# A third slot in the buffer of input batches ahead of the transposes

**Profile.** One profiled execution on the slowest core, in us unless ns is written; L12 is line 12 of the kernel. 1 busy time (PEld: TensorE's weight loads), 2 busy tenths in 40 slices (PEclk: granted clock), 3 DMA queues, 4 the chain that ended last, 5 costly groups with the idle time before them and its releaser, 6 DMA issues. The chain is left out here.

```text
span 1055.0 us, 11399 instructions; the slowest of 8 cores (1042.9 to 1055.0 us)
## 1 busy us (share of the span) xinstructions
PE 600.6 (57%) x2834; PEld 226.6 (21%) x2834; DVE 314.5 (30%) x735; ACT 262.7 (25%) x720; POOL 96.9 (9%) x101
## 2 busy tenths in 40 slices
PE   0077556613556675556666665554238677677682
PEld 0032222201112221122222221111113232232230
DVE  0021112101332322333323223233161735608305
ACT  0010001501333332332323223331003131240322
POOL 2000000100000000000000000000034306033030
PEclk9997788655666666666676666666569889897886
DMA  9934532797333333323333333324220040130101
GB/s 118 138 71 90 105 61 45 102 183 144 75 63 68 70 74 62 78 67 68 67 77 66 70 70 74 73 63 70 57 50 1 20 110 1 60 71 21 60 1 80
DMA packets 178142, 75.05 MB, mean 71 GB/s; under 512 B 165920, under 2 KB 166048, under 8 KB 178080
## 3 DMA queue, kind: packets, MB, share of 16 engines
q1 hardware_dynamic: 165248, 48.37, 23.1%
q0 software_dynamic: 12832, 25.96, 13.3%
HBM read 43.01 MB, written 8.39 MB: 49 GB/s over the span
## 5 line engine op out<-in xcount | busy, mean ns | idle before, releaser
L502 ACT ACTIVATE p<-psc,konst 128x384 bf16<-128x384 f32 x272 | 155.5, 576 | 350.3 <-PE psc L490 339.5
L570 PE MATMUL po<-pt,vt 128*64 128x128 bf16 x408 | 62.8, 287 | 183.4 <-DMA pt<-p16n 183.2
L484 PE MATMUL psc<-maskq,ident 128*128 128x384 bf16 x272 | 104.9, 422 | 35.7 <-ACT p L502 31.0
L607 PE MATMUL pwo<-w16o,ao 128*128 128x512 bf16 x272 | 100.9, 538 | 22.5 <-DVE ao L590 22.5
L867 PE MATMUL pr<-w16r,xr 128*128 128x512 bf16 x256 | 69.1, 434 | 59.3 <-DVE xk L845 32.5
L590 DVE CAST ao<-po 128x512 bf16<-128x512 f32 x34 | 23.5, 692 | 241.4 <-PE po L575 241.4
L930 PE MATMUL pr<-w16vf,kact 128*128 128x512 bf16 x256 | 68.4, 435 | 33.0 <-DVE g L944 20.0
L570 PEld LDWEIGHTS po<-pt,vt 128*64 128x64 bf16 x408 | 35.8, 141 | 218.4 <-issue 218.4
L296 PE MATMUL paP<-xfm,w16k 128*128 128x512 bf16 x40 | 17.4, 614 | 97.0 <-DMA xfm<-x16t 97.0
L529 DVE TENSOR_SCALAR p16n<-p,rall 128x384 bf16<-128x384 bf16 x272 | 65.4, 310 | 0.1
L575 PE MATMUL po<-pt,vt 128*64 128x128 bf16 x408 | 64.3, 290 | 0.0
(11 more groups left out here) (68 smaller groups left out, 561.9 us busy)
## 6 DMA issues: line engine op xcount, KB each, us to landing
x<-xpad POOLq DMA_DIRECT2D x17, 512.0 KB, 4.0
out<-out SPq DMA_DIRECT2D x16, 512.0 KB, 2.6
x16t<-xpad POOLq DMA_DIRECT2D x5, 1024.0 KB, 9.1
pt<-p16n SPq DMA_TRANSPOSE x136, 2.8
w16q<-wq POOLq DMA_DIRECT2D x1, 2048.0 KB, 32.8
w16o<-wo POOLq DMA_DIRECT2D x1, 2048.0 KB, 18.8
w16r<-wr POOLq DMA_DIRECT2D x1, 2048.0 KB, 31.0
w16kf<-wkf POOLq DMA_DIRECT2D x1, 2048.0 KB, 43.5
```

Of the source, the lines that this page charges most:

```text
L484: e.matmul(psc[:, HH % 3, 0:WIN], ident[:, :], maskq[:, :], start=True, stop=False)
L502: e.activation(p16[:, tau % 2, h, :], psc[:, H % 3, 0:WIN], AF.Exp, bias=konst[:, 0:1], accum_out=sall[:, h:h + 1]).then_inc(bEX.sem, 1)
L570: last = e.matmul(po[0:64, slot * 128:(slot + 1) * 128], lhs, pt16[:, slot_a, c * 128:(c + 1) * 128], start=(c == 0), stop=(c == 2), tile_ ...
L607: e.matmul(pwo[:, nh * 512:(nh + 1) * 512], ao16[:, tau % 2, kc, :], w16o[:, kc, nh * 512:(nh + 1) * 512], start=(kc == 0), stop=False)
```

**Timings so far.**

| what | value |
|---|---|
| time, median of 2 runs | 1055.55 us (1053.29 to 1057.82) |
| the profiled execution's own time | 1056.58 us |
| its span on the slowest core (core 6) | 1055.0 us |
| spans of the 8 cores | 1042.9 to 1055.0 us |
| TensorE busy | 600.6 us, 57% |
| VectorE, ScalarE, GpSimd busy | 314.5, 262.7, 96.9 us |
| TensorE waits at the head of the projection groups for the transposes into `xfm` | 97.0 us in 5 waits |
| GpSimd waits for the transposes before it issues a batch | 109.1 us in 3 waits |

**Reference program.**

```python
q = (x @ Wq + bq); k = (x @ Wk + bk); v = (x @ Wv + bv)      # 16, 2 and 2 heads of 64
scores = einsum('bgrsd,bgswd->bgrsw', qg, k_win)             # window of 256 around each token
out = einsum('bgrsw,bgswd->bgrsd', softmax(scores), v_win)
x = layernorm(x + (out @ Wo + bo))
xr = mu_r * x + (1 - mu_r) * x_prev;  xk = mu_k * x + (1 - mu_k) * x_prev
r = sigmoid(xr @ W_r.T);  k = xk @ W_k.T
x = layernorm(x + r * (square(relu(k)) @ W_v.T))
```

**Patch.**

`x16t` gets three slots in place of two. At the head of group g the kernel now also asks for batch g + 2, and the load that overwrites a slot waits for the group three back. So batches 0, 1 and 2 are issued one after the other at the start without a wait; batch 3 waits for the transposes of group 0, and batch 4 for those of group 1.

```diff
-        nc.sbuf_tensor("x16t", [128, 2, 4, D], BF16) as x16t,
+        nc.sbuf_tensor("x16t", [128, 3, 4, D], BF16) as x16t,
...
                 e.dma_start(
-                    x16t[:, b % 2, 0:rows // 128, :],
+                    x16t[:, b % 3, 0:rows // 128, :],
                     xpad.ap()[512 * b:512 * b + rows, :].rearrange(
                         "(a p) n -> p a n", p=128)).then_inc(ch.sem, 16)
...
             load_xbatch(g)
             load_xbatch(g + 1)
+            load_xbatch(g + 2)
...
-                slot = (m // 4) % 2
+                slot = (m // 4) % 3
...
-            xb_war[g + 2] = tuple(grp_tr)
+            xb_war[g + 3] = tuple(grp_tr)
```

**Outcome.** The kernel now needs 0.67% more time.

The kernel after takes 1064.26 us (median of 28 runs, 1062.16 to 1077.53), against 1057.53 us for the kernel before (27 runs). The ratio is 1.0067, with a 95% interval of 1.0051 to 1.0083: the change costs 7.1 us (5.4 to 8.8), which is within 2% but clear of the noise. The ratio, and the 7.1 us worked out from it, compare only executions without the chip's second, slower state; the medians and ranges are of all executions, so the two medians lie 6.7 us apart.

What follows compares the result with a forecast made beforehand. The prediction took TensorE's wait for the first six transposes as what the change lengthens, later stages moving with it: 0 saved, 4 us lost, 1055.5 + 4 = 1059.5 us, range 1053 to 1068 us.

Steps and rivals of the forecast that it cites:

- the step that carries it: Projection stage: batch 2's load, issued early, shares the DMA engines with the first six transposes, delaying the first matmul 4 us.
- had slack before: Projection stage: batch 2's load lands near 65 us, its first reader starts at 75.91 us, some 10 us of slack.
- its early issue saves nothing: Projection stage: a third slot takes nothing from TensorE's 10.75 us idle between groups; expected saving 0.
- it runs into the first six transposes: Projection stage: the new load moves its data from about 48 to 57 us, with the DMA engines already full.
- The term that was mis-sized: First matmul's delay: half of the new load's about 9 us, 4 us by estimate, from sharing engines with transposes.
- three or four of the six transposes in flight: Projection stage, about 48 to 57 us: the last three or four of the first six transposes are in flight.
- The way to a much slower kernel that was named: First transposes take 9.8 us each in place of about 3.3; two rounds of three, 13 us, about 1069 us.

**Why the prediction was right, and which term of it was too small.**

**The direction and the step that carries it were right.** The prediction said that the third batch (batch 2) had slack before, that its early issue saves nothing, and that it runs into the first six transposes, for which TensorE waits. All three hold. TensorE's idle time ahead of the second projection group is 10.66 us after and 10.75 us before, on the slowest cores. With three slots but every batch issued as before, the kernel takes 1.0006 times the time of the kernel before (0.9981 to 1.0030). With two slots and nothing but an additional load of 512 rows behind the first two, it takes 1063.22 us, beside 1063.15 us for the change and 1056.17 us for the kernel before on the same chip. That the absolute time fell into the range says little: 1053 to 1068 us held everything from a small gain to a loss of 12 us. The forecast lies 4.8 us below the measured 1064.26 us; 2.0 us of that come from the time before, which was put at 1055.5 us from two runs and is 1057.53 us over 27, the rest from the size of the loss, 4 us against 7.1.

**The main cause.** The early load of batch 2 holds back the first transposes for its whole time on the DMA engines, and TensorE has nothing to do until all six of the first group have landed. From the first transpose's issue to the first matmul it takes 19.2 us after and 12.7 us before, as means of the 8 cores: 6.5 us, of a measured loss of 7.1 us (5.4 to 8.8). TensorE's waits at the heads of the five projection groups sum up to 101.1 us after and 94.3 us before, as means of the cores. The cost grows with the rows that are loaded there: 3.3 us for 256, 5.8 and 6.9 us in two runs with 512 and 12.4 us for 1024. In all eight traces, and on all 8 cores of each, the first transpose lands between 0.1 us ahead of the last load that was in flight and 1.2 us behind it.

**Later stages only pass it on.** The attention stage's weight loads are issued at 195.3 us after and 188.3 us before, as means of the cores. The first matmul moved by 6.2 us (from 52.7 to 59.0 us), so 0.7 us came later. TensorE's waits ahead of the third and fourth group are 11.8 and 11.7 us after, where they were 11.5 and 11.4 us; a second run of the kernel after has 11.3 and 11.5 us there, so that part isn't the change's.

**The term that was mis-sized.** The prediction put the delay at 4 us, "half of that" of the 9 us that the load takes from issue to landing, as if the transposes and the load shared the engines evenly. Two things are wrong in it, and they partly cancel. First, the 9 us hold the time ahead of the load's packets too: on the slowest core before it is issued at 55.8 us, and 502 of its packets move from 58.5 to 64.0 us. In the queue behind another load it adds only 5.8 us (batch 1 lands at 47.6 us, batch 2 at 53.4 us on the slowest core after). Second, half isn't what the transposes pay: they pay the whole of it. Half doesn't follow even from even sharing. The prediction had three or four of the six transposes in flight when batch 1 lands. In fact none of them had landed by then (48.0 us on the slowest core before), and 5703 of their 6336 packets were still to move. From 48.0 us to the first matmul:

```profile
q1 hardware_dynamic: 5703, 1.41, 93.8%
```

That is some 7.6 us of work by an estimate from the rate of transposes alone (5092 packets in 6.8 us, below), more than the load's 5.8. The load would have ended first, and the last transpose would have waited for all of it. What shows that the two don't share evenly either is the kernel before with an additional load of 1024 rows: even sharing would have capped the delay at the transposes' own time, 10.6 us, and would have let the first transpose land well ahead of the load. The delay was 12.4 us, and both landed at 63.9 us. The packets by queue show how, in the three stretches of the kernel after that batch 1's and batch 2's landings bound (each line has packets, MB and the share of 16 engines; q0 carries the loads, q1 the transposes). From 41.8 us, the first transpose's issue, to 47.6 us:

```profile
q0 software_dynamic: 439, 0.87, 92.9%
q1 hardware_dynamic: 353, 0.09, 19.8%
```

From there to 53.4 us:

```profile
q1 hardware_dynamic: 891, 0.22, 104.7%
q0 software_dynamic: 133, 0.26, 23.2%
```

And from 53.4 us to the first matmul:

```profile
q1 hardware_dynamic: 5092, 1.26, 94.1%
```

The transposes need 6336 packets. In the first 11.6 us they move 1244 of them, and then 5092 in 6.8 us, with the loads out of the way. The kernel before has 572 - 68 = 504 fewer load packets behind its first transpose; at the rate of the first stretch, 439 packets in 5.8 us, 504 take 6.7 us by that estimate, near the measured 6.5 us. In all three sizes tried here, the load that was put on the busy engines ahead of the wait was paid in full, though it stood in another queue.

**The row that already said so.** The kernel before had the same thing on a small scale: its first transpose, issued at 43.1 us with batch 1 still in flight, took 6.0 us and not the usual 3.3, and landed 1.1 us behind batch 1. Read that way, the same trace gives an estimate: the transposes are held until batch 2 lands, and batch 1 landed 4.9 us behind batch 0, so the delay is about 5 us and not 4.

**The way to a much slower kernel that was named** (each transpose at 9.8 us as beside the attention stage's weights, two rounds of three, +13 us) didn't come. The first transpose does take 12.3 us after, but the hold is taken once for the three in flight (12.3, 11.4 and 8.6 us), and the last three take 3.1 to 3.3 us again.

**What to carry to other kernels.**

A deeper prefetch pays only if someone waits for the load. Before adding a slot, compare the landing of the load with the start of its first reader (here about 65 and 76 us): with slack there, the slot saves nothing. Then look at what is on the DMA engines at the new time of issue, and charge the load's full time on the engines (here 5.8 us, and not the 9 us from issue to landing) to any transfer on the critical path that is issued before the load has landed. Here the wait for the slot had done a useful job: it kept a load that nobody needed yet behind transposes that everybody needed.

**What the hardware showed that was not expected.**

Beside a load, the transposes slow down out of proportion, and the load moves more slowly too. In the kernel after, a transpose packet takes 0.941 x 16 x 6.8 us / 5092 = 20 ns alone, and 1.047 x 16 x 5.8 us / 891 = 109 ns while the last of batch 2 moves. A load packet doesn't take longer there (162 ns, against 196 ns in the stretch before), but only 133 of them move in 5.8 us, where 439 did. The engines' share is higher in the mixed stretch (1.28, both queues together, against 0.94), yet the GB/s are less than half of those alone. The DMA view of 47.6 to 53.4 us and then of 53.4 to 60.2 us:

```profile
DMA packets 1024, 0.48 MB, mean 82 GB/s; under 512 B 899, under 2 KB 899, under 8 KB 1024
```

```profile
DMA packets 5092, 1.26 MB, mean 186 GB/s; under 512 B 5092, under 2 KB 5092, under 8 KB 5092
```

A DMA share of 1 is thus no sign that the engines move what they can. The hold isn't peculiar to the first group either: in the kernel after (core 2), two small transposes of v issued while a batch was loading took 4.9 and 4.5 us in place of about 2.5 us, and landed 0.6 and 0.5 us behind that load. With 1024 additional rows this mixed stretch lasts longer; on the slowest core the 8.7 us from 55.2 to 63.9 us run at 69 GB/s:

```profile
DMA packets 1292, 0.60 MB, mean 69 GB/s; under 512 B 1134, under 2 KB 1134, under 8 KB 1292
```

The Trainium skill says, in "DMA: Bandwidth & Descriptors", section "Queues, rings and completion order", that each DMA engine takes turns between its queues, a packet at a time. From 47.6 to 53.4 us this case's trace fits that if turns are counted in bytes (0.22 MB of transposes, 0.26 MB of loads); from 41.8 to 47.6 us it doesn't (0.09 against 0.87 MB, with up to three transposes issued). Why the early stretch goes almost wholly to the loads, and why a transpose packet takes so much longer beside a load, no run here shows. The Trainium skill, in "Advanced Engine Details and Errata", section "X-Bar Transpose (TRN2)", has transposes as fast as plain transfers: alone each moves at the same rate here (186 GB/s for the transposes above; 184 GB/s for a load alone, from 58.5 to 64.0 us on the slowest core before), side by side the rule doesn't help.
